# Rows of query and key operands interleaved by fours, so that one transfer writes both key groups

**Trace summary.** One profiled execution on the slowest core, in us unless ns is written; L12 is line 12 of the kernel. 1 busy time (PEld: TensorE's weight loads), 2 busy tenths in 40 slices (PEclk: granted clock), 3 DMA queues, 4 the chain that ended last, 5 costly groups with the idle time before them and its releaser, 6 DMA issues.

```text
span 532.8 us, 7185 instructions
## 1 busy us (share of the span) xinstructions
PE 423.2 (79%) x2702; PEld 214.2 (40%) x2702; DVE 272.0 (51%) x458; ACT 216.7 (41%) x335; POOL 117.2 (22%) x103
## 2 busy tenths in 40 slices
PE   3999675567964099998999896279598999999995
PEld 3655221132752044543454442044343544444442
DVE  0014736628554059676876580026549555555552
ACT  0026416076100043486575866162543334433431
POOL 9400000003300011020412073102323212222222
PEclk9999959679755569599989987679989999999998
DMA  8840002000656600000000000459170342400000
GB/s 300 337 160 1 0 0 80 1 1 3 104 94 104 151 2 10 2 11 11 2 12 2 11 4 16 95 138 234 27 159 10 81 95 69 110 0 11 12 0 21
DMA packets 13934, 33.06 MB, mean 62 GB/s; under 512 B 7548, under 2 KB 7804, under 8 KB 13388
## 3 DMA queue, kind: packets, MB, share of 16 engines
q1 hardware_dynamic: 9532, 30.63, 23.2%
q10 hardware_dynamic: 4368, 1.97, 1.3%
HBM read 21.32 MB, written 1.18 MB: 42 GB/s over the span
## 4 chain that ended last, share of the span: by engine, by line
PE 56%; DVE 13%; SPq 11%; ACT 10%; DMA 5%; issue 4%; POOLq 0%; POOL 0%; DVEq 0%; ACTq 0%
PE ps L1380 12%; PE ps L1410 10%; PE ps L1124 7%; PE ps L1322 6%; SPq L350 6%; PE ps L1118 5%; PE ps L1287 4%; PE ps L1306 4%; DVE work L1087 4%; SPq L380 3%; DMA QT<-placing 2%; ACT early L757 2%; PE ps L1422 2%; SPq L406 2%; PE ps L1264 2%
## 5 line engine op out<-in xcount | busy, mean ns | idle before, releaser
L968 DVE TENSOR_REDUCE small<-ps 128x1 f32<-128x512 f32 (+3 forms) x160 | 92.7, 632 | 66.3 <-PE ps L1287 65.0
L1087 DVE TENSOR_TENSOR work<-early,ps 128x512 f32<-128x512 f32 x96 | 65.7, 686 | 73.8 <-ACT early L791 44.0
L1380 PE MATMUL ps<-QT,KT 64*128 64x512 f32 x384 | 82.0, 437 | 24.0 <-DMA QT<-low 10.5
L757 ACT ACTIVATE early<-ps 128x1024 f32<-128x1024 f32 (+3 forms) x96 | 73.8, 809 | 64.5 <-PE ps L1306 63.8
L791 ACT ACTIVATE early<-ps 128x512 f32<-128x512 f32 x96 | 56.5, 598 | 100.3 <-PE ps L1380 95.0
L1306 PE MATMUL ps<-QT,KT 64*128 64x512 f32 (+3 forms) x192 | 49.2, 461 | 27.7 <-DMA QT<-placing 23.6
L1287 PE MATMUL ps<-KT,QT 64*128 64x512 f32 (+3 forms) x192 | 67.7, 479 | 3.6 <-DVE small L968 2.2
L1124 PE MATMUL ps<-work,params 128*128 128x512 f32 (+2 forms) x104 | 51.2, 696 | 18.7 <-DVE work L862 12.3
L1380 PEld LDWEIGHTS ps<-QT,KT 64*128 64x128 f32 x384 | 39.8, 190 | 63.8 <-issue 29.4
L1410 PE MATMUL ps<-work,early 128*64 128x512 f32 x256 | 63.7, 619 | 0.8 <-DVE work L1087 0.8
L553 POOL TENSOR_TENSOR work<-work 128x512 f32<-128x512 f32 x24 | 30.8, 1282 | 121.9 <-DVE work L1075 121.9
(11 more groups left out here) (132 smaller groups left out, 400.0 us busy)
## 6 DMA issues: line engine op xcount, KB each, us to landing
early<-routing_weights SPq DMA_DIRECT2D x32, 256.0 KB, 6.2
early<-in_x SPq DMA_DIRECT2D x2, 2304.0 KB, 17.9
early<-in_x SPq DMA_DIRECT2D x2, 2048.0 KB, 12.7
QT<-high SPq DMA_DIRECT2D x32, 64.0 KB, 2.3
QT<-high SPq DMA_DIRECT2D x8, 256.0 KB, 4.7
QT<-low SPq DMA_DIRECT2D x8, 256.0 KB, 5.1
KT<-kparts SPq DMA_DIRECT2D x24, 64.0 KB, 2.3
work<-in_rope SPq DMA_DIRECT2D x2, 512.0 KB, 5.2
```

The lines of the kernel that those rows point to most:

```text
L757: act.activation(PT[:, G % 4, a::2, 0:w], ps[:, bank:bank + 2, 0:w], ACT.Exp, scale=float(HD) ** -0.5).then_inc(probs_ready, 1)
L968: dve.tensor_reduce(dst, src, AX.X, ALU.max).then_inc(maxed, 1)
L1087: dve.tensor_tensor(hid[:, n % 6, :], silu1[:, n % 4, :], ps[:, 2 + n % 2, :], ALU.mult).then_inc(hid_ready, 1)
L1380: return pe.matmul(ps[:, bank, :], w[rows, q, i, :], cut(t[k // 2], k % 2)[rows], start=term == 0, stop=term == 2)
```

**Starting point.**

| | before |
|---|---|
| median of 3 runs | 532.42 us |
| profiled execution, its time | 534.54 us |
| its span | 532.8 us |
| TensorE matmul busy | 423.2 us (79%) |
| VectorE busy | 272.0 us (51%) |
| ScalarE busy | 216.7 us (41%) |
| GpSimd busy | 117.2 us (22%) |

**Computes.**

```python
h = _rmsnorm(x, ln1_w)
q = (h @ wq.T).reshape(Bx, Tx, NH, HD).transpose(0, 2, 1, 3)
k = (h @ wk.T).reshape(Bx, Tx, NKV, HD).transpose(0, 2, 1, 3)
v = (h @ wv.T).reshape(Bx, Tx, NKV, HD).transpose(0, 2, 1, 3)
...
q = q * cos + _rotate_half(q) * sin
k = k * cos + _rotate_half(k) * sin
k = jnp.repeat(k, NREP, axis=1)
v = jnp.repeat(v, NREP, axis=1)
scores = jnp.einsum('bhtd,bhsd->bhts', q, k) / jnp.sqrt(jnp.float32(HD))
causal = jnp.tril(jnp.ones((Tx, Tx), dtype=bool))
scores = jnp.where(causal[None, None], scores, jnp.float32(-1e+30))
att = jax.nn.softmax(scores, axis=-1)
y = jnp.einsum('bhts,bhsd->bhtd', att, v).transpose(0, 2, 1, 3).reshape(Bx, Tx, Cx)
x = x + y @ wo.T
```

**Change tried.** Row 4i + kind now holds number i of a pair of heads, one per key group: kind 0 is the spare row (maxima against ones), kinds 1 to 3 the parts. So one transfer of 32 rows, each fourth partition, writes both groups, and 9 transfers stack a batch. The query weights are permuted so that the heads of a pair lie side by side. Values alternate with ones, so that one transfer moves all denominators of a turn, and 2 move its maxima. On GpSimd the memsets of `KT` and `QT` come after the padding copies, and there are four single rows of ones instead of two pairs.

```diff
-HEAD_ORDER = [0, 2, 1, 3]
+HEAD_OF = [0, 2, 1, 3]
...
         def stack_queries(queue, b):
             for a in range(HEADS // KV):
-                for g in range(KV):
-                    src = CHAN * (b % 2) + HD * (2 * g + a)
-                    for at, part in ((0, high), (HD, high), (3 * HD, low)):
-                        queue.dma_start(QT[CHAN * g + at:CHAN * g + at + HD, b, a, :].bitcast(F32),
-                                        part[src:src + HD, b // 2, :].bitcast(F32)).then_inc(queries_in[b], 16)
+                src = CHAN * (b % 2) + 32 * a
+                for kind, part in ((1, high), (2, high), (3, low)):
+                    queue.dma_start(QT[kind:P:4, b, a, :].bitcast(F32),
+                                    part[src:src + 32, b // 2, :].bitcast(F32)).then_inc(queries_in[b], 16)
         @block.sync
...
             sp.dma_start(sin_t, rope_d[1]).then_inc(rope_in, 16)
             def stack_keys(b):
-                for g in range(KV):
-                    src = CHAN * (b // 2) + 32 * (b % 2) + HD * g
-                    for at, part in ((0, khigh), (HD, klow), (3 * HD, khigh)):
-                        sp.dma_start(KT[CHAN * g + at:CHAN * g + at + HD, b, :].bitcast(F32),
-                                     part[src:src + HD, :].bitcast(F32)).then_inc(keys_in[b], 16)
-
-            sp.wait_ge(pads_blank, 7)
+                src = CHAN * (b // 2) + 32 * (b % 2)
+                for kind, part in ((1, khigh), (2, klow), (3, khigh)):
+                    sp.dma_start(KT[kind:P:4, b, :].bitcast(F32),
+                                 part[src:src + 32, :].bitcast(F32)).then_inc(keys_in[b], 16)
+
+            sp.wait_ge(pads_blank, 9)
             sp.wait_ge(rot_split, 2)
             stack_queries(sp, 0)
             sp.wait_ge(rot_split, 4)
...
                 b, half = HALVES[k]
                 sp.wait_ge(max_staged, k + 1)
-                for h in range(HEADS):
-                    r = CHAN * (h // 2) + 32
-                    sp.dma_start(cut(QT[r:r + 2, b, h % 2, :], half).bitcast(F32),
-                                 placing[2 * h:2 * h + 2, k % 2, :].bitcast(F32)).then_inc(max_placed[k % 2], 16)
+                for a in range(HEADS // KV):
+                    sp.dma_start(cut(QT[0:P:32, b, a, :], half).bitcast(F32),
+                                 placing[4 * a:4 * a + 4, k % 2, :].bitcast(F32)).then_inc(max_placed[k % 2], 16)
             def denominators(k):
...
                     sp.wait_ge(attn_ready, k - 1)
                 else:
                     sp.wait_ge(den_blank, 1)
-                for h in range(HEADS):
-                    sp.dma_start(cut(rden, k % 2)[32 * h:32 * h + HD],
-                                 cut(attn_o[b], half)[32 * h + HD:32 * h + 2 * HD]).then_inc(den_in[k % 2], 16)
+                sp.dma_start(cut(rden, k % 2)[0:P:2], cut(attn_o[b], half)[1:P:2]).then_inc(den_in[k % 2], 16)
             moves = [(-1, maxima_to_queries, 0)]
             for n in range(NSTEP):
...
                 pool.memset(xpad[p][:, 0:TAPS - 1], 0.0).then_inc(pads_blank, 1)
             pool.memset(zeros, 0.0).then_inc(pads_blank, 1)
             pool.wait_ge(pads_blank, 3)
-            pool.memset(kt_flat.bitcast(F32), 0.0).then_inc(pads_blank, 1)
-            pool.memset(qt_flat.bitcast(F32), 0.0).then_inc(pads_blank, 1)
-            pool.wait_ge(pads_blank, 5)
-            pool.memset(kt_flat[32:34].bitcast(F32), 1.0).then_inc(pads_blank, 1)
-            pool.memset(kt_flat[96:98].bitcast(F32), 1.0).then_inc(pads_blank, 1)
-            pool.wait_ge(pads_blank, 7)
-
             for n in (1, 3):
                 pool.wait_ge(x_in[n], 16)
                 pool.tensor_copy(xs[n % 3][:, TIME // 2:XROWS], xs[n % 3][:, TIME // 2 - 1:TIME // 2]
                                  .broadcast_to([P, STRIDE, VARS])).then_inc(pad_ready, 1)
+            pool.memset(kt_flat.bitcast(F32), 0.0).then_inc(pads_blank, 1)
+            pool.memset(qt_flat.bitcast(F32), 0.0).then_inc(pads_blank, 1)
+            pool.wait_ge(pads_blank, 5)
+            for r in range(0, P, 32):
+                pool.memset(kt_flat[r:r + 1].bitcast(F32), 1.0).then_inc(pads_blank, 1)
+            pool.wait_ge(pads_blank, 9)
+
             pool.wait_ge(patches_ready, BATCH)
             flatV = V.rearrange("p b j g d -> p (b j g) d")
-            pool.memset(flatV[:, :, HD:32], 1.0).then_inc(v_blank, 1)
+            pool.memset(flatV[:, :, 1:32:2], 1.0).then_inc(v_blank, 1)
             for i in range(len(rot_items)):
                 pool.wait_ge(rot_taken, 2 * i + 2)
...
                 act.wait_ge(v_ready, b % 2 + 1)
                 act.wait_ge(v_blank, 1)
                 p = b // 2
-                act.activation(V[:, b, :, :, 0:HD].rearrange("p j g d -> p (j g) d"),
+                act.activation(V[:, b, :, :, 0:32:2].rearrange("p j g d -> p (j g) d"),
                                ps[:, 3 + b % 2, 2 * P * p:2 * P * (p + 1)].rearrange("p (n d) -> p n d", d=HD),
                                ACT.Copy).then_inc(v_placed, 1)
...
                     act.wait_ge(pv_done, G - 3)
                 bank = 3 + 2 * (n % 2)
                 act.wait_ge(logits_t, n + 1)
-                act.activation(PT[:, G % 4, a::2, 0:w], ps[:, bank:bank + 2, 0:w], ACT.Exp,
+                act.activation(PT[:, G % 4, 2 * a:2 * a + 2, 0:w], ps[:, bank:bank + 2, 0:w], ACT.Exp,
                                scale=float(HD) ** -0.5).then_inc(probs_ready, 1)
                 for slot in ring_after.get(n, []):
                     take(slot)
...
                                   start=part == 0, stop=False, skip_group_check=True)
                 for n, h in enumerate(heads):
                     at = n * ns * P
-                    mm = pe.matmul(ps[:, bank, at:at + ns * P], QT[rows, b, h % 2, P * tb:P * (tb + 1)],
+                    mm = pe.matmul(ps[:, bank, at:at + ns * P], QT[rows, b, h // 2, P * tb:P * (tb + 1)],
                                    KT[rows, b, P * s0:P * (s0 + ns)], start=not diag, stop=True, skip_group_check=diag)
                 mm.then_inc(scores_ready, 1)
...
                 if j == 0 and G:
                     pe.wait_ge(o_out, k)
                 for h in range(HEADS):
-                    mm = pe.matmul(ps[32 * h:32 * h + 32, 7, t0 - HALF * half:HALF], V[:, b, j, h // 2, :],
+                    mm = pe.matmul(ps[32 * h:32 * h + 32, 7, t0 - HALF * half:HALF], V[:, b, j, h % 2, :],
                                    PT[:, G % 4, h, 0:t1 - t0], start=(j == 0), stop=(j == (SBLK - 1 if half else SBLK // 2 - 1)))
                 mm.then_inc(pv_done, 1)
...
     put("ssm_B", _pair_diag(a["L0_attn_B_w"].T))
     put("ssm_C", np.concatenate([_pair_diag(a["L0_attn_C_w"].T)] * 2, 0))
     put("out_w", _pair_diag(a["L0_attn_out_w"].T))
-    wq, wk = a["L0_ffn_wq"], a["L0_ffn_wk"]
+    wq = a["L0_ffn_wq"].reshape(HEADS, HD, CHAN)[HEAD_OF].reshape(HEADS * HD, CHAN)
+    wk = a["L0_ffn_wk"]
     put("wq", _pair_diag(wq.T))
     put("wq_rot", _pair_diag(wq[rot].T))
     put("wk", _pair_diag(wk.T))
...
```

More of the change, by code:

```diff
@@ L77, in max_units @@
         if n < 3:
-            units += [(tb, s0, n, (0, 1)), (tb, s0, n, (2, 3))]
+            units += [(tb, s0, n, (0, 2)), (tb, s0, n, (1, 3))]
         else:
-            units += [(tb, s0, n, (h,)) for h in HEAD_ORDER]
+            units += [(tb, s0, n, (h,)) for h in range(HEADS)]
     return units
@@ L516, in split_weights @@
                 pool.wait_ge(moe_w_in, 32)
-                pool.wait_ge(keys_in[BATCH - 1], 16 * 3 * KV)
+                pool.wait_ge(keys_in[BATCH - 1], 16 * 3)
                 pool.wait_ge(logits_t, max(n for n, (k, gi) in enumerate(steps) if HALVES[k][0] < 2) * 2 + 2)
@@ L688, in denominators_log @@
             def denominators_log(k):
-                act.wait_ge(den_in[k % 2], 16 * HEADS * (k // 2 + 1))
+                act.wait_ge(den_in[k % 2], 16 * (k // 2 + 1))
                 act.activation(cut(rden, k % 2), cut(rden, k % 2), ACT.Ln).then_inc(den_log, 1)
@@ L733, in place_max @@
                 if k >= 2:
-                    act.wait_ge(max_placed[k % 2], 16 * HEADS * (k // 2))
+                    act.wait_ge(max_placed[k % 2], 16 * HEADS // KV * (k // 2))
                 act.activation(placing[:, k % 2, :], ps[0:2 * HEADS, slot_bank("turn", k, 0), :], ACT.Copy).then_inc(max_staged, 1)
@@ L966, in find_max @@
                 src = ps[:, at % 3, 0:nh * ns * P].rearrange("p (h s) -> p h s", h=nh)
-                dst = maxima[:, tb // 4, h:h + nh, tb % 4] if s0 == 0 else maxima_far[:, h:h + nh, tb - 4]
+                to = maxima[:, tb // 4, :, tb % 4] if s0 == 0 else maxima_far[:, :, tb - 4]
+                dst = to[:, h::2] if nh > 1 else to[:, h:h + 1]
                 dve.tensor_reduce(dst, src, AX.X, ALU.max).then_inc(maxed, 1)
@@ L1272, in max_slot @@
                 if unit_order.index((b, i)) in first_unit:
-                    pe.wait_ge(keys_in[b], 16 * 3 * KV)
-                    pe.wait_ge(queries_in[b], 16 * 3 * HEADS)
```

(8 more changed lines are left out.)

**Forecast.** The prediction took the queue that issues transfers as the bound: 23 us gained at the first probability, less 4 to 5 for transfers, plus 1 to 3 for later maxima and denominators, about 22 us; 510 us, 8 in 10 between 503 and 517.

**Outcome.** New time over old: 0.944, so faster.

The changed kernel takes 502.26 us (median of 4 runs, 500.87 to 503.57) against 532.1 us before: ratio 0.944, 95% interval 0.9408 to 0.9473, 29.8 us faster. That is just under the range of 503 to 517 us. TensorE, VectorE and ScalarE did the same work: TensorE was busy 423.2 us before and is busy 422.4 us in a span 31.5 us shorter. GpSimd is busy 7.1 us longer (124.3 against 117.2).

What follows compares the result with a forecast made beforehand.

Steps and rivals of the forecast that it cites:

- What bounded the kernel: Before the first probability matmul: the queue issuing transfers, not an engine, kept TensorE idle 20.6 us waiting for the first maxima.
- 23 us less 4 to 5: First probability matmul: at about 164 us instead of 186.9, 23 us gained, of which slower transfers may give back 4 to 5.
- the term for the later maxima and denominators: Later turns: fewer issues for maxima and denominators add 1 to 3 us, since TensorE waited only 0.7 us more there.
- the transfers as the new pace: Stacking: same bytes in half the time, DMA engines already about 60% busy; transfers may set the pace, giving back 4 to 5 us.
- TensorE's clock: After the wait for the first maxima: a shorter pause may let the clock rise sooner; no size given.
- The strongest way to a slower end: Stacking issues of 32 rows cost twice those of 16, moved memsets delay first stages some 5 us: 537 us; slower 0.03.
- whatever the size: On the issuing queue: an issue costs the same whatever its size, 0.63 us each for keys and for small maxima.

**Why the prediction fell short.**

- **What bounded the kernel: right, and the main cause.** The prediction said that the issuing queue, not an engine, set the start of the probability stage: 72 stacking issues lay ahead of the first maxima while TensorE sat idle for 20.6 us. The measured outcome comes mainly of cutting these to 36. With only the stacking transfers cut into two again, in the new layout, the kernel took 524.1 us against 502.26, and TensorE again waited 20.07 us instead of 3.33. The stretch from the first stack to the first probability matmul went from 55.1 to 32.9 us, 22.2 us; the prediction had 23 us less 4 to 5.
- **The step that failed: the size of the term for the later maxima and denominators.** Fewer issues of these were to add 1 to 3 us, because TensorE waited only 0.7 us more for maxima in the stretch that was read (135 to 222 us of the trace before). With maxima and denominators in four transfers each again, and the stacks as changed, the kernel took 511.02 us: 8.8 us more (7.7 by the ratios to the kernel before), about three times the upper end of the term. That stretch ended long before the stage does, at 342 us, and held one of the four later turns at which TensorE waited for maxima. Over the whole span the matmuls waited 3.0 us at these four, and the weight loads ahead of them 4.8 us, in overlapping time. The denominators were not looked at by themselves; what they cost is time on the queue. At the end of the attention four issues of denominators held the queue for 2.40 us, ahead of the transfers that the experts wait for; one issue holds it for 0.46 us, and the stretch from the last output copy to the experts went from 10.5 to 8.5 us. By one trace each of eight kernels, fewer issues of maxima save about 3.6 us between the first probability matmul and the last output copy and about 1 us ahead of it. With the 1.9 us at the end these are about 6.6 us; where the rest of the 8.8 arises is not shown.
- **A second size that was off: the transfers as the new pace.** 4 to 5 us were set aside because the DMA engines were about 60% busy. The matmul now starts 4.9 us after the last maxima issue ends (154.63 + 1.18 to 160.70) instead of 3.4 us: 1.5 us given back.
- **The sum with the measured terms.** 21.8 us for the stacks and 8.8 for maxima and denominators are 30.6 (28.1 by the ratios), against 29.8 measured. The prediction had 18 to 19 and 1 to 3, which make 19 to 22, and took the upper end, about 22.
- **TensorE's clock: not shown.** The prediction held it possible that a shorter pause lets it rise sooner. The granted clock from 150 to 170 us was 0.50, the lower of its levels (1.2 GHz), before and after. With TensorE busy from the first probability matmul on, it stayed at 0.50 for the first 10 us before and for the first 9 us after, so at most a small part of the gain comes from there.
- **The strongest way to a slower end did not come about.** Three issues of 32 rows took 1.88 us, as long as three of 16, and the memsets moved alone left the time at a ratio of 0.9996 (0.9961 to 1.0031).
- **Open:** in the profiled run the first stacking transfer came 4.1 us earlier than before, in a stretch where, but for the order of the query weights, only GpSimd's memsets differ. In the five traces with the same program up to there it came at 127.8 to 130.4 us. With the memsets of the changed kernel put back ahead of the padding copies it came at 131.9 us, and the kernel took 503.67 us (501.5 to 507.16) against 502.26. Such a lead cannot be the main cause, but neither the memsets, nor the arrival of the input, nor the clock is shown to make it.

The Trainium skill, in "Perfetto Trace Analysis", section "What "DMA-bound" means", counts a kernel as bound by transfers also where the issuing engine's sequencer is solid with DMA slices. The trace agrees: 72 issues of 0.63 us nearly back to back, with the DMA engines behind them 59% busy (139 to 154 us, before). The section adds that large descriptors are what matters in that case. Here the measurement decides otherwise: the rows moved kept their size of 4 KB (64 KB in 16 rows, 128 KB in 32), only the number of transfers was halved, and that was worth 21.8 us.

The Trainium skill, in "DMA: Bandwidth & Descriptors", section "Rules for kernel authors", advises one transfer over two to disjoint halves of the partitions. This case agrees: one transfer of 128 KB landed in 2.6 us, one of 64 KB in 2.3.

**What to carry to other kernels.**

Where one queue issues in program order, count the issues ahead of the first transfer that an engine waits for, and multiply by the measured time of one issue: rows that can be laid out so that one strided transfer serves two destinations halve that time at once. For the small transfers of each turn, read the waits over the whole stage to its end, and those of weight loads beside those of matmuls, without adding what overlaps. Then ask what the same queue issues next: behind the last denominators came the transfers that the experts waited for, so there each issue saved was time saved.

**What the runs showed of the hardware.**

- Up to 128 KB the time of an issue hardly depends on what it moves: 0.63 us for 64 KB and for 128 KB, and about 0.5 us for a denominator transfer of 64 rows against about 0.6 us for each of four of 16. It is not so whatever the size, as the prediction has it: of the eight transfers of 256 KB ahead of the experts the first three took 0.59 to 0.64 us to issue, the other five 1.17 to 1.32 us (after).
- Busy DMA engines were not full ones. From 139 to 154 us before they were 59% busy and moved 96 GB/s; from 135 to 150 us after, 78% busy and 199 GB/s: twice the rate for a third more busy time. Scaled by the rate, the share of before would have come to 122% (59% times 199 / 96).
